# A decoder kernel: the variance guard is added inside ACT's square root, and DVE adds the rotary bias in two of five tiles of heads

## What was changed

In the LayerNorms the addition of epsilon on DVE (L1231) is dropped: ACT takes the root of the variance with epsilon as its bias, a column of constants that POOL sets once. In the head norm the scaling by 1/128 and the addition of epsilon (L1521) are dropped likewise: ACT's root has scale 1/128 and that bias. ACT's waits for L1521 become waits for L1518. The addition of the bias table is done by DVE for tiles with n % 5 of 1 and 3, three steps after their `parts`, and by POOL for the others, two steps after `rotated` as before.

```diff
+        def shifted_by(n):
+            return "dve" if n % 5 in (1, 3) else "pool"
+        def shifted(n):
+            return qk_ready[shifted_by(n)], sum(shifted_by(m) == shifted_by(n) for m in range(n + 1))
 # PE
             def qk_turn(n):
-                pe.wait_ge(qk_ready, n + 1)
+                pe.wait_ge(*shifted(n))
 # ACT
             def deviations(k, g):
                 act.wait_ge(var_ready, 2 * k + g + 1)
-                nc.scalar.activation(rstd[:, 4 * g:4 * g + 4], rstd[:, 4 * g:4 * g + 4], ACT.Sqrt).then_inc(std_ready, 1)
+                nc.scalar.activation(rstd[:, 4 * g:4 * g + 4], mv[:, 4 * g:4 * g + 4, 1], ACT.Sqrt,
+                                     bias=guard[:, 0:1]).then_inc(std_ready, 1)
...
                     if n >= 2:
-                        act.wait_ge(hvar_ready, n - 1)
+                        act.wait_ge(*banks.emptied(("qkv", (n - 2) // 5, (n - 2) % 5)))
                     nc.scalar.activation(a_sq[:, n % 2, :], banks.bank(key), ACT.Square).then_inc(sq_ready, 1)
                 if 1 <= n <= 5 * NT:
-                    act.wait_ge(hvar_ready, n)
-                    nc.scalar.activation(a_ss[:, (n - 1) % 4, :], a_ss[:, (n - 1) % 4, :], ACT.Sqrt).then_inc(hstd_ready, 1)
+                    act.wait_ge(*banks.emptied(("qkv", (n - 1) // 5, (n - 1) % 5)))
+                    nc.scalar.activation(a_ss[:, (n - 1) % 4, :], a_ss[:, (n - 1) % 4, :], ACT.Sqrt, bias=guard[:, 0:1],
+                                         scale=1.0 / P).then_inc(hstd_ready, 1)
 # DVE, normalise
-                    V.bn_aggr(mv[:, t, :], stats[:, t, :]).then_inc(dve_step, 1)
-                steps[0] += 4
-                dve.wait_ge(dve_step, steps[0])
+                    ins = V.bn_aggr(mv[:, t, :], stats[:, t, :])
+                ins.then_inc(var_ready, 1)
                 r = rstd[:, 4 * g:4 * g + 4]
-                V.tensor_scalar(r, mv[:, 4 * g:4 * g + 4, 1], LN_EPS, None, ALU.add).then_inc(var_ready, 1)
 # DVE, parts
-                dve.wait_ge(*banks.emptied(key))
-                V.tensor_scalar(a_ss[:, n % 4, :], a_ss[:, n % 4, :], 1.0 / P, LN_EPS, ALU.mult, ALU.add).then_inc(hvar_ready, 1)
+            def biased(n):
+                i, s = n % 5 // 4, n // 5 % 2
+                dve.wait_ge(m_scaled, n + 1)
+                V.tensor_tensor(m1_of(n), m1_of(n), a_bt[:, i, s, :].unsqueeze(1).to_broadcast([P, 4, P]),
+                                ALU.add).then_inc(qk_ready["dve"], 1)
...
-            for n in range(5 * NT + 1):
+            for n in range(5 * NT + 3):
                 if n < 5 * NT:
                     parts(n)
-                if n >= 1:
+                if 1 <= n <= 5 * NT:
                     dve.wait_ge(hstd_ready, n)
                     V.reciprocal(a_ss[:, (n - 1) % 4, :], a_ss[:, (n - 1) % 4, :]).then_inc(hinv_ready, 1)
+                if n >= 3 and shifted_by(n - 3) == "dve":
+                    biased(n - 3)
 # POOL
+            G.memset(guard[:, 0:1], LN_EPS).then_inc(guard_set, 1)
...
             for n in range(5 * NT + 2):
                 if n < 5 * NT:
                     rotated(n)
-                if n >= 2:
+                if n >= 2 and shifted_by(n - 2) == "pool":
                     biased(n - 2)
```

More of the change, by code:

```diff
@@ L101, in decoder @@
         ones = sb("ones", [P, P])
-        pool_tick = sb("pool_tick", [P, 8])
+        guard = sb("guard", [P, 8])
         arena = nc.sbuf_base
@@ L307, in decoder @@
         std_ready = sem("deviations_ready")
-        hvar_ready = sem("head_variances_ready")
         hstd_ready = sem("head_deviations_ready")
@@ L314, in decoder @@
         ones_set = sem("ones_set")
+        guard_set = sem("variance_guard_set")
         w_exp = sem("rwkv_exp_ready")
@@ L346, in decoder @@
         m_sum = sem("rotated_summed")
-        qk_ready = sem("rotated_ready")
+        qk_ready = {"pool": sem("rotated_ready_by_pool"), "dve": sem("rotated_ready_by_dve")}
         sh_ready = sem("scores_shifted")
@@ L960, in turned_norm @@
                 ht_out(k)
+            act.wait_ge(guard_set, 1)
             for g in range(2):
@@ L1734, in biased @@
                 pool.wait_ge(m_scaled, n + 1)
-                G.tensor_tensor(m1, m1, a_bt[:, i, s, :].unsqueeze(1).to_broadcast([P, 4, P]), ALU.add).then_inc(qk_ready, 1)
+                G.tensor_tensor(m1, m1, a_bt[:, i, s, :].unsqueeze(1).to_broadcast([P, 4, P]), ALU.add).then_inc(qk_ready["pool"], 1)
             for n in range(5 * NT + 2):
```

## What the kernel has to compute

```python
def _layernorm(x, axis=-1, eps=1e-05):
    m = jnp.mean(x, axis=axis, keepdims=True)
    v = jnp.var(x, axis=axis, keepdims=True)
    return (x - m) / jnp.sqrt(v + eps)

# _L1_attn_ref, x as (2, 512 tokens in all, 256) of the decoder's 1024 rows
    qkv = jnp.einsum('bsh,oh->bso', x, w_qkv)
    q, k, v = jnp.split(qkv, [H * D, (H + HKV) * D], axis=-1)
    q = _layernorm(q, qn_g, qn_b)          # over the 128 of each head, with gain and bias
    k = _layernorm(k, kn_g, kn_b)
    q = q * cos + _rotate_half(q) * sin
    k = k * cos + _rotate_half(k) * sin
    ...                                    # causal softmax attention, output projection

# the decoder
    x = x + _L0_attn_ref(_layernorm(x), ...)
    x = x + _L0_xattn_ref(_layernorm(x), ctx_512, ...)
    x = x + _L0_ffn_ref(_layernorm(x), ...)
    x = x + _L1_attn_ref(_layernorm(x), ...)
    x = x + _L1_xattn_ref(_layernorm(x), ctx_512, ...)
    x = x + _L1_ffn_ref(_layernorm(x), ...)
```

## The kernel as it stood

| | |
|---|---|
| runs | 1518.2, 1528.69, 1526.54 us |
| profiled execution | 1517.35 us, span 1515.6 us, mean granted TensorE clock 0.946 |
| busy over the span | PE 1384.6 us (91%), DVE 909.2 (60%), POOL 860.8 (57%), ACT 642.2 (42%) |
| stage of the change | first L1515 at 927.3 us, last transposition at 1045.8 us |
| one token tile (five tiles of heads and the values) | 14.21 us: ACT's Square begins, after a wait for PE, at 983.38 and at 997.59 us |
| in 935 to 1040 us | POOL busy 95.4 us (L1729 48.2, L1735 47.2); PE idle before L444, ended by POOL's L1735: 10.0 us; L1521 x38, mean 749 ns |
| PE from the transposition to the next product, not stalled | 985.34 to 985.77 us |
| two products back to back (eight matmuls, L436), chain of waits | 3.45 us |

### Its profile

The page is one execution under the profiler, slowest core; times in us unless marked ns, Lnnn a source line. Parts: engine busy times, 40 slices in busy tenths (PEclk is TensorE's granted clock), DMA queues, the critical chain, the costliest instruction groups (busy, mean ns, idle before and its releaser), DMA issues.

```text
span 1515.6 us, 21060 instructions
## 1 busy us (share of the span) xinstructions
PE 1384.6 (91%) x7568; PEld 904.4 (60%) x7568; DVE 909.2 (60%) x1615; ACT 642.2 (42%) x1630; POOL 860.8 (57%) x766
## 2 busy tenths in 40 slices
PE   6579998999999999999998576998999989989998
PEld 3466554555555555555557553445777855578887
DVE  6855666566666666666642527996664126656555
ACT  2320112344444444444440323887663238834332
POOL 4415001588988988888891434887442016615554
PEclk9787999899999999999999787998999999989999
DMA  9300111000000000000007220000000042000000
GB/s 251 108 1 9 34 35 42 5 11 8 8 9 10 8 8 11 8 8 11 8 4 254 77 80 19 1 1 1 1 1 25 1 121 71 1 1 1 1 1 29
DMA packets 53375, 48.64 MB, mean 32 GB/s; under 512 B 18048, under 2 KB 49688, under 8 KB 52760
## 3 DMA queue, kind: packets, MB, share of 16 engines
q1 hardware_dynamic: 52504, 45.20, 10.8%
q0 software_dynamic: 768, 2.10, 0.4%
HBM read 34.18 MB, written 4.72 MB: 26 GB/s over the span
## 4 chain that ended last, share of the span: by engine, by line
PE 78%; DVE 9%; ACT 6%; POOL 3%; issue 2%; DMA 1%; SPq 0%; DVEq 0%; POOLq 0%; ACTq 0%
PE PS L436 73%; PE PS L444 4%; ACT s_sc L1131 2%; DVE s_mx L1542 1%; ACT a_m L1089 1%; DVE r_den L1285 1%; POOL a_m L1735 1%; DVE HN L1235 1%; PE PS L580 1%; POOL a_m L1729 1%; ACT a_sq L1098 1%; ACT QKT L947 1%; DVE pm L1363 1%; DVE r_den L1282 1%; POOL PWS L1676 0%
## 5 line engine op out<-in xcount | busy, mean ns | idle before, releaser
L1676 POOL TENSOR_TENSOR PWS<-PWS 128x1024 f32<-128x1024 f32 x160 | 379.8, 2374 | 68.6 <-ACT PWS L1029 52.4
L1029 ACT ACTIVATE PWS<-PS 128x512 f32<-128x512 f32 (+1 forms) x416 | 227.8, 595 | 277.2 <-PE PS L436 264.6
L1363 DVE TENSOR_REDUCE pm<-PS 128x2 f32<-128x1024 f32 x192 | 227.4, 1221 | 77.0 <-PE PS L436 76.5
L436 PE MATMUL PS<-PWS,KVR 128*64 128x256 f32 (+1 forms) x1664 | 206.7, 386 | 0.0
L436 PE MATMUL PS<-QALL,KH 128*128 128x512 f32 (+1 forms) x416 | 187.2, 450 | 1.5 <-ACT PWS L1029 1.5
L436 PE MATMUL PS<-QM,KL 68*128 68x512 f32 (+1 forms) x416 | 166.0, 399 | 0.0
L436 PEld LDWEIGHTS PS<-PWS,KVR 128*64 128x64 f32 (+1 forms) x1664 | 109.5, 136 | 85.8 <-issue 34.5
L1750 POOL TENSOR_SCALAR s_sc<-s_sc,s_ri 128x128 f32<-128x128 f32 (+1 forms) x256 | 104.0, 425 | 93.3 <-DVE s_ri L1549 93.3
L436 PEld LDWEIGHTS PS<-QALL,KH 128*128 128x128 f32 (+1 forms) x416 | 77.6, 186 | 72.2 <-issue 35.9
L1131 ACT ACTIVATE s_sc<-PS,s_nb 128x128 f32<-128x128 f32 (+1 forms) x256 | 104.4, 433 | 4.5 <-DVE s_nb L1545 4.5
L1542 DVE TENSOR_REDUCE s_mx<-PS 128x2 f32<-128x512 f32 (+2 forms) x112 | 65.7, 611 | 48.2 <-PE PS L436 48.2
(11 more groups left out here) (279 smaller groups left out, 2858.7 us busy)
## 6 DMA issues: line engine op xcount, KB each, us to landing
QALL<-qlo SPq DMA_DIRECT2D x32, 128.0 KB, 2.4
QM<-QALL SPq DMA_DIRECT2D x64, 64.0 KB, 2.0
f_w<-in_L_ffn_w_dram SPq DMA_DIRECT2D x2, 2048.0 KB
a_nat<-in_L_attn_w_qkv_dram SPq DMA_DIRECT2D x1, 3072.0 KB, 21.5
x_wq<-in_L_xattn_Wq_dram SPq DMA_DIRECT2D x1, 2048.0 KB, 9.6
x_wo<-in_L_xattn_Wo_dram SPq DMA_DIRECT2D x2, 1024.0 KB, 7.0
a_wo<-in_L_attn_w_o_dram SPq DMA_DIRECT2D x1, 2048.0 KB, 20.9
m_wd<-in_L_ffn_Wd_dram SPq DMA_DIRECT2D x1, 2048.0 KB, 8.5
```

What stands on the lines that cost most here:

```text
L436: return nc.tensor.matmul(o, a, b, start=start, stop=stop, **kw)
L1029: nc.scalar.activation(PW[c][0:rows, j * HALF:(j + 1) * HALF], PS[0:rows, k % 2 * 512:(k % 2 + 1) * 512], ACT.Exp).then_inc(p_ready, 1)
L1363: ins = V.tensor_reduce(pm[u % 2][:, :, i // 3, i % 3], src, AX, ALU.max)
L1676: G.tensor_tensor(ACC[:, :], PW[0][:, :] if i == 0 else ACC[:, :], PW[i + 1][:, :], ALU.add).then_inc(acc_step, 1)
```

## Expected

PE, DVE and POOL were taken to turn in one loop of 14.21 us per token tile, eight times. Stage some 8 us longer, LayerNorms about 2.5 us back: 5 us worse, part left to slack, so 1529 us, range 1514 to 1542.

## On the chip

Change in run time: +0.64%.

The changed kernel took 1534.26 us in the median of six runs (1533.55 to 1536.49), the kernel before beside it 1526.74 us (1518.2 to 1528.69): ratio 1.0064, 95% interval 1.0037 to 1.0091. It is 0.6% slower.

The account below looks back on a forecast made before the run.

Parts of the forecast that it names:

- the sum: Whole kernel: stage some 8 us longer, LayerNorms about 2.5 us back, together 5 us worse.
- slack that no row showed: Whole kernel: part of the 5 us was left to slack not seen, giving 1529 us.
- The delay of the transposition: Tile 3 of a round: PE can transpose at about 990.15 instead of 988.06, 2.1 us later.
- slower rival: POOL's next bias addition goes ahead of waiting DVE: 1.27 us more a round, 1545 us; slower by over 1% 0.13.
- DVE and POOL shut each other out: DVE's bias addition, with two SBUF inputs, is shut out by POOL until 989.48, then takes about 0.65 us.
- The later stalls of a round give back about 1.0 us: PE's later stalls in a round vanish, giving back about 1.0 us; round grows about 1 us, stage some 8.
- The slack that the values' product was to give to the second tile: Tile 1 of a round: the values' product was to serve as slack; no size given.
- The gain of the LayerNorms: LayerNorms: twelve times 0.17 us and a semaphore step, about 2.5 us back, nearly all on the path.
- The move of the scaling in the head norm: Head norm: L1521, 0.75 us on DVE and slowed by POOL, is taken out of a round.

## Looking back

### Why the prediction was right, and what it missed

The prediction was 1529 us, range 1514 to 1542, no change within 1%. The measured 1534.26 us lies in the range, and +0.6% is within 1%, on the side that the sum pointed to (5 us worse, which from 1526.5 us is 1531.5; 2.5 us of that were taken off for slack that no row showed). In part this is luck. Between the two traced executions the span grew by 16.7 us, three times the sum; the medians are only 7.5 us apart, and most executions of the kernel before were longer, and at a lower mean clock, than its traced one.

**The main cause.** DVE adds the bias table of the fourth tile of a round (one token tile: five tiles of heads and the values) behind the products and the sum of squares of a later tile, so PE gets it 2.1 us later than POOL delivered it and stalls for 2.14 us. That alone makes a round 1.0 us longer, 15.23 us in place of 14.21, and in five of the rounds PE's granted clock falls to its lower level behind the stall, which costs another 1.7 us each. With the same DVE instructions in another order, the addition ahead of those products, the stage took 118.2 us instead of 132.4 (118.5 in the kernel before), and the kernel 1518.22 us, ratio to before 0.9942 instead of 1.0064. With all additions left to POOL the stage took 114.8 us and the kernel 1516.12.

**The delay of the transposition: right.** The prediction put the fourth tile's transposition at 6.8 us into the round. It came 6.79 us into it, and each term held: the sum of squares ended 5.4 us into the round, POOL's running instruction 6.2, and DVE's addition took 0.55 us from there to its end. The prediction's slower rival, 1545 us, was that POOL's next addition goes ahead of the waiting DVE. It didn't in the changed kernel: POOL's came after, 1.73 us long in place of 1.27. It did with the additions moved and the scaling left on DVE, because POOL's addition then began 0.07 us ahead of DVE's, which took 1.74 us; that kernel took 1554.14 us.

**DVE and POOL shut each other out: right.** The same addition took 653 ns with POOL idle, in the kernel that kept the scaling, and 1297 ns in the median in the changed kernel. Exclusion by itself isn't the loss, as the kernel with the other order has it as well (1486 ns in the median) and its stage is no longer than before.

**The later stalls of a round give back about 1.0 us, so a round grows by 1 us and the stage by some 8: right at full clock only.** The one round of the six that kept a granted clock of 1.00 took 15.23 us against 14.21. With the clock held up by matmuls put into the stall, the stage took 125.7 us, 7.2 more than before. The slack that the values' product was to give to the second tile fell short by a stall of 0.15 us.

**The step that failed: the clock was left out of the sum.** The prediction priced the stall of PE and not what PE's clock does behind it. In five rounds the clock fell to 1.2 GHz for 3.4 us behind the stall, and four matmuls took 3.03 us in place of 1.88; such a round took 16.9 us. The stage grew by 13.9 us, not by 8. With four more matmuls on PE inside the stall the clock stayed at 1.00, every round took 15.24 us and six rounds 8.4 us less, though PE did more work. The Trainium skill, "TensorE: Matmul & The Clock Gate", section "What's actually happening", says that PE's clock is halved or not by how busy PE has been; the rows agree in that the clock was at 0.50 behind the stall and at 1.00 with the stall filled. Why stalls of 2.51 and 2.14 us in two other rounds left it at 1.00 is open.

**The gain of the LayerNorms: half or less of what was put.** The prediction gave 2.5 us, the removed instruction and a step twelve times. It is 0.11 us at ten of twelve places, 1.1 us, since ACT's root grew from 205 to 297 ns with its bias from SBUF.

**The move of the scaling in the head norm** was right in direction: with it and the LayerNorms' part alone the kernel was 0.5% faster (0.9949, interval 0.9923 to 0.9975), and the stage 3.7 us shorter.

**What stays open.** The stage grew by 13.9 us in the traces, yet the medians differ by 7.5. All three traced executions of the kernel before took 1517 to 1521 us, most others 1524 to 1530, and the longer ones had the lower mean clock (0.946 at 1516.27 us, 0.938 at 1530.05). The traces don't show in which part of the kernel the longer ones lose it. For the same reason the gains of the two faster variants against the kernel before, 7 and 9 us in the medians, are only in part explained: their stages are 0.3 and 3.7 us shorter. Against the kernel with all additions on POOL, the changed kernel's stage is 17.6 us longer and its median 18.1 us. The 3.7 us behind the stage go with the clock: it was at its lower level for 37.7 us there against 29.4 in the traced execution before, which at half clock is up to 4.2 us. Why it fell there was not tried.

### What to carry to other kernels

When work moves to another engine, ask at which place in that engine's order it stands and when PE needs it, not only how many microseconds become free: the same two additions made the stage 13.9 us longer behind the next tile's work and left its length as it was ahead of it. A wait that PE did not have before is to be priced with the clock behind it; here 2.1 us of stall made a round 1 us longer by itself, and 1.7 us more in five rounds by the clock. When two engines exclude each other, read from the end of the other's running instruction, and see which of the two was issued first. And before a stage's growth is compared with the medians, see whether the traced execution had the clock of the others.

### What the runs showed of the hardware

- In five rounds of the changed kernel a stall of 1.98 to 2.15 us, with PE otherwise busy, was followed by 3.4 us at 1.2 GHz. One of 2.14 us in the seventh round, one of 2.51 us in the first and two of 3.09 us in the kernel that kept the scaling on DVE were not, so in these runs the length of a stall alone did not decide it. Stalls of 1.40 us in every round (the order with the addition first) left the clock at 1.00 throughout.
- Of DVE and POOL, whoever was issued first ran first: DVE waiting 0.7 us made POOL's next addition 0.46 us longer (1.73 for 1.27), POOL 0.07 us ahead made DVE's 1.1 us longer (1.74 for 0.65).
- DVE's scaling of four elements a partition took 0.75 us on average, ending with POOL's instruction in the rows read, where the same shape took 0.17 us elsewhere.
- ACT's root with its bias from SBUF took 297 ns in place of 205.
